# Attention row scores: four single PSUM banks in place of two pairs of banks

**Profiler page.** The page is one execution under the profiler, slowest core; times in us unless marked ns, Lnnn a source line. Parts: engine busy times, 40 slices in busy tenths (PEclk is TensorE's granted clock), DMA queues, the critical chain, the costliest instruction groups (busy, mean ns, idle before and its releaser), DMA issues. The chain is left out here.

```text
span 2967.4 us, 50450 instructions
## 1 busy us (share of the span) xinstructions
PE 2722.6 (92%) x19008; PEld 1932.7 (65%) x19008; DVE 2237.8 (75%) x4415; ACT 1468.1 (49%) x2532; POOL 748.3 (25%) x850
## 2 busy tenths in 40 slices
PE   7968999999999999576899999999999995999998
PEld 4641333333333332254899999999999984999997
DVE  7978788878888886176888888888888863666665
ACT  4542777777777777355322232232222223666664
POOL 4540121212121212264232222322232220111011
PEclk9986999999999999787999999999999997999999
DMA  6875464645464642374444444444445435665663
GB/s 209 271 236 91 80 102 82 101 82 102 82 101 82 101 82 44 112 239 152 91 102 100 100 114 122 106 104 98 98 109 131 108 87 202 210 220 206 220 207 113
DMA packets 349739, 385.89 MB, mean 130 GB/s; under 512 B 18868, under 2 KB 299832, under 8 KB 339000
## 3 DMA queue, kind: packets, MB, share of 16 engines
q1 hardware_dynamic: 349496, 382.67, 50.4%
HBM read 221.91 MB, written 159.91 MB: 129 GB/s over the span
## 5 line engine op out<-in xcount | busy, mean ns | idle before, releaser
L652 DVE CUSTOM_DVE_ANT_0 att_masked_rows<-att_row_ps,att_wide_mask 128x1024 bf16<-128x1024 f32 (+7 forms) x1024 | 726.7, 755 | 188.2 <-PE att_row_ps L726 174.2
L614 ACT ACTIVATE att_probs<-att_col_ps 128x512 f32<-128x512 f32 (+3 forms) x1536 | 667.6, 493 | 298.1 <-PE att_col_ps L748 284.5
L726 PE MATMUL att_row_ps<-att_k,att_q 96*128 96x512 bf16 (+3 forms) x1536 | 440.4, 340 | 71.8 <-DVE att_mx L652 43.9
L1259 PE MATMUL disp_ring<-moe_phi,moe_xfT 128*128 128x128 f32 x4096 | 483.5, 277 | 9.8 <-ACT disp_kept L1226 7.2
L1247 POOL TENSOR_TENSOR disp_probs<-disp_probs,disp_inverse 128x1024 f32<-128x1024 f32 x128 | 301.6, 2356 | 737.4 <-DVE disp_inverse L1183 737.4
L1231 ACT ACTIVATE disp_probs<-disp_probs 128x1024 f32<-128x1024 f32 x128 | 135.3, 1057 | 700.2 <-DVE disp_probs L1167 700.2
L1272 PE MATMUL disp_slots_ps<-disp_probs,moe_xf 128*128 128x128 f32 x4096 | 478.3, 275 | 2.7 <-POOL disp_probs L1247 2.7
L1259 PEld LDWEIGHTS disp_ring<-moe_phi,moe_xfT 128*128 128x128 f32 x4096 | 472.6, 194 | 10.7 <-ACT disp_kept L1226 7.7
L1272 PEld LDWEIGHTS disp_slots_ps<-disp_probs,moe_xf 128*128 128x128 f32 x4096 | 469.9, 192 | 4.6 <-POOL disp_probs L1247 3.1
L748 PE MATMUL att_col_ps<-att_q,att_k 99*128 99x512 bf16 (+3 forms) x1536 | 449.2, 332 | 18.8 <-ACT att_probs L614 18.4
L748 PEld LDWEIGHTS att_col_ps<-att_q,att_k 99*128 99x128 bf16 x1536 | 145.6, 97 | 372.6 <-issue 198.2
(11 more groups left out here) (114 smaller groups left out, 3103.2 us busy)
## 6 DMA issues: line engine op xcount, KB each, us to landing
logits<-disp_kept SPq DMA_DIRECT2D x128, 512.0 KB, 5.3
comb_rows<-logits SPq DMA_DIRECT2D x64, 1024.0 KB, 5.4
parts<-qkv_parts SPq DMA_DIRECT2D x64, 384.0 KB, 2.8
att_q<-parts SPq DMA_DIRECT2D x192, 128.0 KB, 5.1
att_k<-parts SPq DMA_DIRECT2D x192, 128.0 KB, 7.6
v_ones<-qkv_v_ones SPq DMA_DIRECT2D x16, 1024.0 KB, 5.7
att_v<-v_ones SPq DMA_DIRECT2D x32, 512.0 KB, 10.2
att_T<-att_o_sb SPq DMA_DIRECT2D x32, 512.0 KB, 3.1
```

Source lines behind the costliest of these rows:

```text
L614: ins = act.activation(probs[i][:, h, 0:width], col_ps[slot][:, 0:width], ACT.Exp, scale=float(HD) ** -0.5)
L652: ins = dve.tensor_tensor_reduce(masked_rows[slot][:, i * HALF:i * HALF + n], src, wide_mask[:, S - n:S], 1.0, NEG, ALU.add, ALU.max, mx[: ...
L726: ins = pe.matmul(dst, q_rows[g][0:SCORE_ROWS, h, qt * P:(qt + 1) * P], k_rows[g][0:SCORE_ROWS, h, k0:k0 + width], start=True, stop=True)
L1259: ins = pe.matmul(ring[slot][:, b, :], xfT[:, e, b * S + t * P:b * S + (t + 1) * P], phi_sb[:, e, bass.ds(c * P, P)], start=(e == 0), stop ...
```

**Starting point.**

- time, median of three (lowest, highest): 2966.43 us (2965.19, 2968.81)
- profiled execution, time: 2969.1 us
- profiled execution, span: 2967.4 us
- granted TensorE clock, mean: 0.963
- PE busy: 2722.6 us (92%)
- DVE busy: 2237.8 us (75%)
- ACT busy: 1468.1 us (49%)
- row maxima on DVE, first to last start: 224.5 to 1168.4 us

**Reference program.**

```python
def _L0_attn_ref(Q, W_packed, b_packed, W_out, b_out):
    qkv = Q @ W_packed + b_packed
    q, k, v = jnp.split(qkv, 3, axis=-1)
    qh, kh, vh = (heads(q), heads(k), heads(v))
    scores = jnp.einsum('bhqd,bhkd->bhqk', qh, kh) / math.sqrt(HD)
    causal = jnp.tril(jnp.ones((seq, seq), dtype=bool))
    scores = jnp.where(causal, scores, -jnp.inf)
    probs = jax.nn.softmax(scores, axis=-1)
    attn = jnp.einsum('bhqk,bhkd->bhqd', probs, vh)
    joined = attn.transpose(0, 2, 1, 3).reshape(batch, seq, d)
    return joined @ W_out + b_out

x = L0_attn_Q
x = x + _layernorm(_L0_attn_ref(_layernorm(x, axis=-1), ...), axis=-1)
x = x + _layernorm(_L0_ffn_ref(_layernorm(x, axis=-1), ...), axis=-1)
```

**Modification.** Each of the four banks becomes a buffer of its own, with its own pair of semaphores. A row tile of over 512 keys becomes two units: the first 512 keys, which the mask does not reach, are reduced by a plain maximum; the rest are masked and reduced as before, starting from the maximum that the first half left. The halves of one head lie four units apart, on the same bank. Tiles of up to 512 keys are one unit for each head. The matmuls stay the same in number and size, and their order in a round changes only within a row tile. The place of the transposed maxima moves from the fifth of 24 groups to the thirteenth of 48 units.

```diff
@@ -404,7 +404,8 @@
         k_rows = [sb(f"k{g}", [P, QUAD, S], BF16) for g in range(NQUAD)]
         v_ones = [sb(f"v{g}", [P, KT, VW]) for g in range(NQUAD)]
         wide_mask = sb("wide_mask", [P, S], BF16)
-        masked_rows = [sb(f"masked_rows{i}", [P, S], BF16) for i in range(2)]
+        NROW = 4
+        masked_rows = [sb(f"masked_rows{i}", [P, HALF], BF16) for i in range(NROW)]
         gate = sb("gate", [1, 2])
         NPROB = 4
         probs = [sb(f"probs{i}", [P, QUAD, HALF]) for i in range(NPROB)]
@@ -416,7 +417,7 @@
         neg_rest = sb("neg_rest", [P, QUAD * QT])
         shift = sb("shift", [P, SHIFT_ROWS, QUAD * QT], BF16)
         shift_T = sb("shift_T", [SHIFT_ROWS * QUAD * QT, P], BF16)
-        row_ps = [ps(f"row_ps{i}", [P, 2, HALF]) for i in range(2)]
+        row_ps = [ps(f"row_ps{i}", [P, HALF]) for i in range(NROW)]
         NCOL = 3
         col_ps = [ps(f"col_ps{i}", [P, HALF]) for i in range(NCOL)]
         o_ps = ps("o_ps", [P, HALF])
@@ -425,7 +426,7 @@
         v_loaded = sems("v_loaded", NQUAD)
         shift_loaded = sems("shift_loaded", NQUAD)
         ones_ready, ones_copied, gate_open = sem("ones_ready"), sem("ones_copied"), sem("gate_open")
-        row_ready, row_used = sems("row_ready", 2), sems("row_used", 2)
+        row_ready, row_used = sems("row_ready", NROW), sems("row_used", NROW)
         col_ready, col_used = sems("col_ready", NCOL), sems("col_used", NCOL)
         probs_masked, probs_used = sems("probs_masked", NPROB), sems("probs_used", NPROB)
         o_out = sem("o_out")
@@ -437,13 +438,17 @@
 
 
 
-        groups = [(qt, (h,)) for qt in reversed(range(HALF // P, QT)) for h in range(QUAD)]
-        groups += [(qt, (h, h + 1)) for qt in reversed(range(HALF // P)) for h in range(0, QUAD, 2)]
-        NG = len(groups)
-        RING = NG // 2
-        TURN_AT = 4
-        TURNED = (slice(0, SHIFT_ROWS * QUAD * QT), 1, slice(HALF - P // 2, HALF))
-        assert TURN_AT % 2 == 0 and len(groups[TURN_AT][1]) == 1 and (groups[TURN_AT][0] + 1) * P <= 2 * HALF - P // 2
+        units = []
+        for qt in reversed(range(QT)):
+            n = (qt + 1) * P
+            units += [(qt, h, 0, min(n, HALF)) for h in range(QUAD)]
+            if n > HALF:
+                units += [(qt, h, HALF, n - HALF) for h in range(QUAD)]
+        NU = len(units)
+        RING = NU // NROW
+        TURN_AT = 12
+        TURNED = (slice(0, SHIFT_ROWS * QUAD * QT), slice(HALF - P // 2, HALF))
+        assert NROW == QUAD and NU % NROW == 0 and TURN_AT % NROW == 0 and units[TURN_AT][3] <= HALF - P // 2
 
 
         blocks = [(1, kt) for kt in range(KT)] + [(0, kt) for kt in range(KT // 2)]
@@ -475,12 +480,9 @@
                     at += block_columns(k)[2]
                     marks.append(at)
                 at += QUAD * block_columns(kv)[2]
-            columns = [(qt + 1) * P * len(heads) + 64 for qt, heads in groups]
-            out = []
-            for m in marks:
-                done = sum(1 for n in range(2 * NG) if sum(columns[:n // 2]) + columns[n // 2] * (n % 2) / 2 <= sum(columns) * m / at)
-                out.append(done)
-            out[-1] = 2 * NG
+            columns = [width + 32 for _, _, _, width in units]
+            out = [sum(1 for n in range(NU) if sum(columns[:n]) + columns[n] / 2 <= sum(columns) * m / at) for m in marks]
+            out[-1] = NU
             return out
 
         def masked_before(k):
@@ -492,16 +494,8 @@
         GATES = gates_before(NB)
         MASKED = [masked_before(NB + i) for i in range(NPROB)]
 
-        def chunks_of(g):
-            qt, heads = groups[g]
-            n = (qt + 1) * P
-            if len(heads) == 2:
-                return [(heads[i], i, 0, n, i == 1) for i in range(2)]
-            return [(heads[0], 0, 0, HALF, False), (heads[0], 1, HALF, n - HALF, True)]
-
-
-        def use(q, gi):
-            return RING * q + gi // 2
+        def use(q, u):
+            return RING * q + u // NROW
 
         def turn_use(q):
 
@@ -640,18 +634,20 @@
 
             @block.vector
             def _(dve):
-                def reduce_group(q, gi, before):
-                    qt, heads = groups[gi]
-                    n = (qt + 1) * P
-                    slot = gi % 2
-                    dve.wait_ge(row_ready[slot], ONE + use(q, gi) + 1)
-                    if not (isinstance(q, int) and q == 0 and gi < 2):
-                        dve.wait_ge(row_used[slot], ONE + use(q, gi))
-                    for i, h in enumerate(heads):
-                        src = row_ps[slot][:, i, 0:n] if len(heads) == 2 else flat(row_ps[slot][:, :, :])[:, 0:n]
-                        ins = dve.tensor_tensor_reduce(masked_rows[slot][:, i * HALF:i * HALF + n], src, wide_mask[:, S - n:S], 1.0, NEG, ALU.add, ALU.max,
-                                                       mx[:, h, qt:qt + 1])
-                    if before is not None and gi == TURN_AT:
+                def reduce_unit(q, u, before):
+                    qt, h, k0, n = units[u]
+                    slot = u % NROW
+                    out = mx[:, h, qt:qt + 1]
+                    dve.wait_ge(row_ready[slot], ONE + use(q, u) + 1)
+                    if k0 + n < (qt + 1) * P:
+                        ins = dve.tensor_reduce(out, row_ps[slot][:, 0:n], AX.X, ALU.max)
+                    else:
+                        if not (isinstance(q, int) and q == 0 and u < NROW):
+
+                            dve.wait_ge(row_used[slot], ONE + use(q, u))
+                        ins = dve.tensor_tensor_reduce(masked_rows[slot][:, 0:n], row_ps[slot][:, 0:n], wide_mask[:, S - n:S], 1.0,
+                                                       out if k0 else NEG, ALU.add, ALU.max, out)
+                    if before is not None and u == TURN_AT:
 
                         ins = turn_shift(before)
                     ins.then_inc(row_used[slot], 1)
@@ -672,8 +668,8 @@
                 def split_maxima(q):
 
 
-                    dve.wait_ge(row_used[0], ONE + use(q, NG - 2) + 1)
-                    dve.wait_ge(row_used[1], ONE + use(q, NG - 1) + 1)
+                    for i in range(NROW):
+                        dve.wait_ge(row_used[i], ONE + use(q, NU - NROW + i) + 1)
                     step = Steps(dve, dve_step, q * DVE_QUAD, DVE_QUAD)
                     mxf = flat(mx[:, :, :])
                     step.done(dve.tensor_scalar(shift[:, 0, :], mxf, -1.0, None, ALU.mult))
@@ -688,11 +684,11 @@
 
                 dve.memset(ones_rows(0), TWO_ONES).then_inc(ones_ready, 1)
                 dve.wait_ge(ones_ready, ONE + 3)
-                for gi in range(NG):
-                    reduce_group(0, gi, None)
+                for u in range(NU):
+                    reduce_unit(0, u, None)
                 split_maxima(0)
-                for gi in range(NG):
-                    reduce_group(1, gi, (0, 0))
+                for u in range(NU):
+                    reduce_unit(1, u, (0, 0))
                 split_maxima(1)
 
                 def body(b, g, two, three):
@@ -702,8 +698,8 @@
                     if b > 0 and g == 2:
                         invert(b - 1)
                     if two:
-                        for gi in range(NG):
-                            reduce_group(q + 2, gi, before)
+                        for u in range(NU):
+                            reduce_unit(q + 2, u, before)
                         split_maxima(q + 2)
                     elif g == NQUAD - 2:
                         dve.wait_ge(row_ready[0], ONE + turn_use(q + 1) + 1)
@@ -713,22 +709,16 @@
 
             @block.tensor
             def _(pe):
-                def row_chunk(q, g, n):
-
-                    gi, part = n // 2, n % 2
-                    qt, heads = groups[gi]
-                    slot = gi % 2
-                    h, bank, k0, width, last = chunks_of(gi)[part]
-                    if part == 0:
-
-                        pe.wait_ge(row_used[slot], ONE + use(q, gi))
-                    dst = row_ps[slot][:, bank, 0:width]
-                    ins = pe.matmul(dst, q_rows[g][0:SCORE_ROWS, h, qt * P:(qt + 1) * P], k_rows[g][0:SCORE_ROWS, h, k0:k0 + width],
-                                    start=True, stop=True)
-                    if part == 1:
-                        if gi == TURN_AT and not (isinstance(q, int) and q == 0):
-                            ins = turn(q - 1)
-                        ins.then_inc(row_ready[slot], 1)
+                def row_unit(q, g, u):
+
+                    qt, h, k0, width = units[u]
+                    slot = u % NROW
+                    pe.wait_ge(row_used[slot], ONE + use(q, u))
+                    ins = pe.matmul(row_ps[slot][:, 0:width], q_rows[g][0:SCORE_ROWS, h, qt * P:(qt + 1) * P],
+                                    k_rows[g][0:SCORE_ROWS, h, k0:k0 + width], start=True, stop=True)
+                    if u == TURN_AT and not (isinstance(q, int) and q == 0):
+                        ins = turn(q - 1)
```

(7 more changed lines are left out.)

**Effect.** Run time went down by 1.1%.

| | before | after |
|---|---|---|
| time, median | 2967.62 us | 2934.08 us |
| lowest to highest of four | 2965.19 to 2971.71 us | 2931.5 to 2938.29 us |
| profiled span | 2967.4 us | 2929.8 us |
| DVE busy on the page | 2237.8 us | 2286.1 us |
| PE busy on the page | 2722.6 us | 2716.0 us |

The ratio is 0.9887, with a 95% interval of 0.987 to 0.9904: the changed kernel takes 33.5 us less, 28 to 39 us by the interval. (The median before is of the three runs of the table further up and one more.) The 512 added instructions cost VectorE 48.3 us, and the time fell nevertheless.

A forecast was written before the change was run, and what follows sets the result against it. While rows are reduced, TensorE was taken to set the pace, busy 188.81 of 200 us. Terms of -30 + 5 + 3 = -22 us gave 2944 us, range 2905 to 2980 us.

The forecast's parts named there:

- TensorE lets go of 30 us of waits: Row reductions: of 43.9 us that matmuls stood until VectorE had read a pair of banks, some 30 us go.
- VectorE can begin a first half sooner: Row reductions: VectorE, which stood 174.2 us for TensorE, can start before the second half is written; no separate gain given.
- VectorE pays 51 to 100 us for the added instructions: Long rows: 512 added VectorE instructions cost 0.10 us each by issue spacing (51 us), some 0.2 by single durations (100 us).
- the forecast 171 to 182: Row reductions, 224.5 to 1168.4 us: VectorE's busy time rises from 160.7 to 171-182 of 200 us, still below TensorE.
- Two rounds ahead of the loop lose 3 to 6 us: Before the loop, where VectorE alone sets the end: 2/32 of the added 51 to 100 us, 3 to 6 us lost.
- ScalarE takes some 3 us back: TensorE's waits for ScalarE, 16.1 us before: some 3 us more may come back there.
- the sum -30 + 5 + 3 = -22 us: Whole kernel: TensorE's waits gone, loss ahead of the loop, waits for ScalarE; together about 2944 us.
- The way to the other side, VectorE holding TensorE up as often as before: Row reductions: added reductions cost 0.2 us each, 6 us and some 15 us of new stops remain, 2987 us; slower 0.19.

**Why the prediction was right, and which of its terms were not.**

The forecast was 2944 us, 22 us less than before; measured were 2934.08 us, 33.5 us less. The main cause: with pairs of banks, TensorE and VectorE stood for one another in turn; with single banks they do so much less. Within the changed kernel, the hand-over alone put back to twos on both sides, nothing else changed, took 3010.58 us, and by single banks 2934.08 us: 76.5 us. (The waits added for this are instructions too; a weight load that VectorE released begins 42 ns behind the release with them and 43 ns without.) The change pays part of that back through VectorE's added instructions and the order that comes with them, 43 us by the same run against the kernel before (2967.62 us), and 33.5 us remain. Of the 43 us, some 30 may be what as much work of VectorE costs under pairs: the kernel before with 60.4 us of other work added to VectorE took 30.0 us longer, and the run by twos has 61.8 us more of VectorE's busy time than the kernel before (2299.6 against 2237.8 us). The other 13 us may be the new order, whose second halves of 128 to 384 columns leave a ring of four banks partly empty. This split of the 43 us is argued: neither the old order with single banks nor the new order with buffers of two banks was tried.

**TensorE lets go of 30 us of waits.** Right in kind, near in size. The matmuls' wait at the row scores fell from 43.9 to 3.4 us, 40 us. But of the 43.9 us, 8 stood ahead of the attention loop (here from its first output copy to its last), where VectorE sets the end anyway, and 10.8 us of idle time before row products, for which the trace names no cause, stay in the loop. There TensorE's idle time fell by 26.5 us (57.1 to 30.5). Added to that is what the forecast left out: TensorE's busy time there fell by 6.8 us too, with the same matmuls. That the two together, 33.3 us, lie near the 30 is in part luck. Matmuls overlap one another in the trace; when their weight loads stand, they can overlap less and cover more time as busy, although the single ones are no longer. The clearest case is the run with hand-over by twos on VectorE's side alone, where 18.3 of the loop's 33.6 added us stood as busy time: the lengths of its matmuls add up to 2456 us (2458 in the changed kernel), but they cover 872.49 us in place of 854.18.
The weight loads' waits for VectorE tell the story better than the matmuls':

| kernel | time, us | weight loads' wait for VectorE at the row scores, us | matmuls' wait, us |
|---|---|---|---|
| changed | 2934.08 | 91.3 | 3.6 |
| changed, 60 us more work for VectorE | 2950.41 | 109.7 | 15.4 |
| changed, TensorE let in by twos | 2957.03 | 146.8 | 25.5 |
| before | 2967.62 | 167.5 | 44.2 |
| changed, VectorE let in by twos | 2971.73 | 163.6 | 14.0 |
| before, 60 us more work for VectorE | 2998.07 | 209.2 | 65.4 |
| changed, both by twos | 3010.58 | 216.9 | 82.1 |

(Sums of the rows for the maxima and for the copy of the transposed maxima.) The third column follows the times but for one pair that lies 4 us apart; the fourth has one kernel far out of its place (14.0 us at 2971.73 us). The rows of the kernel before:

```profile
PEld att_row_ps L726 <- DVE att_mx L652: 154.8, 260, 1.7
...
PEld att_row_ps L726 <- DVE att_shift_T L663: 12.7, 31, 1.1
```

By these rows the weight loads stood for VectorE as often after the change as before it (300 and 291 stops), but half as long each time: 0.30 us in place of 0.58. That fits a release after one bank's reduction in place of a pair's.
The Trainium skill, page "Perfetto Trace Analysis", section "Identifying the Most-Contended Engine", says that the busy share of matmuls is not a good measure of how close TensorE is to its peak, because matmuls are pipelined, and names the share of the peak FLOP rate and the busy share of the weight loads instead. These traces agree on the first: the same 5942 matmuls were busy 854.18 us in one kernel and 872.49 us in another. The waits of the weight loads, which the table uses, are not the page's measure.

**VectorE can begin a first half sooner.** The forecast named this and gave it no price of its own. It is the larger side: undone alone it cost 37.7 us (2971.73 us), against 23.0 us for TensorE's side alone (2957.03 us). VectorE's wait for TensorE fell from 174.2 to 100.0 us with the change, and rose again to 135.2 us when it had to see two banks written.
The Trainium skill, page "Perfetto Trace Analysis", section "Optimizing Tensor Performance", advises that independent groups of matmuls rotate through the banks so that reading one overlaps the next; the changed kernel and the same kernel with its hand-over by twos rotate over the same four banks, and the 76.5 us between them show that the grain of the semaphores belongs to it.

**VectorE pays 51 to 100 us for the added instructions.** Near the low end: 48.3 us on the page (2286.1 against 2237.8), 94 ns each. The spacing of successive instructions, not their single durations, gave the size: a reduction starts while the one before it ends, so that 896 columns lasted 1.08 us and took 1.01 us of the engine's time. VectorE's busy time of 177.90 us in 200 lies inside the forecast 171 to 182, at 4% more work. The 94 ns are not one added instruction alone: the second half starts from a maximum in a tile, which takes some 60 ns more than a constant (last section). Back to back, a whole row of 1024 columns took 1.15 us to the next instruction, its two halves 0.60 and 0.67 us, so 0.12 us more.
The Trainium skill, page "VectorE: DVE Perf Modes", section "The TRN2 errata — SBUF-src ops pay a fixed extra latency per instruction", gives, for a single copy between SBUF tiles, a measured fixed term of about 150 cycles at 0.96 GHz, some 156 ns. Carried over to a reduction that reads PSUM, an estimate by it is 1223 ns for 1024 columns, and the trace shows 1221 ns for one masked reduction; but in succession the added ones cost 94 ns.

**Two rounds ahead of the loop lose 3 to 6 us.** Too much: the loop begins 0.6 us later. VectorE is busy 2.2 us more in these rounds (49.24 against 47.09 us), but its first reduction starts at 223.95 in place of 224.46 us, and the later ones follow with fewer gaps (1.3 us idle in all, against 2.8). By twos on both sides the loop began at 304.8 us, 5.9 us later than after the change.

**ScalarE takes some 3 us back.** Not seen in the matmuls: over the whole of attention their waits for it were 18.4 us before and 17.7 us after. The weight loads' waits for it rose from 110.0 to 122.4 us; what of that is in the time was not separated.

By the profiles the sum -30 + 5 + 3 = -22 us was in fact -26.5 - 6.8 + 0.6 = -32.7 us, beside -33.5 us of the medians: TensorE's idle time fell 3.5 us less than claimed (what ScalarE took back lies within it), 6.8 us of busy time that had no term, and losses ahead of the loop and at ScalarE of 0.6 us in place of 8.

**The way to the other side, VectorE holding TensorE up as often as before.** As often, by the weight loads (300 stops against 291), but for half as long; and the added reductions cost 94 ns in place of 0.2 us. VectorE's work still counts. With 60.2 us more work VectorE is busy 188.74 of 200 us, and 16.3 us of it are seen: 4.2 us ahead of the loop, 14.7 us in it (by the profiled executions, which differ by 18.9 us). That VectorE is below TensorE's share does not make its work free; it costs a quarter of itself with single banks and half of itself with pairs.

**What to carry to other kernels.**

When two engines hand a ring of buffers to each other, count the semaphores as well as the buffers: the same four banks were 76.5 us faster when each was given and taken alone, and each side of the hand-over had its own share. More instructions on the receiving engine can pay for that as long as it has room; price them by the spacing of successive instructions. For stalls of TensorE read the waits of its weight loads too, since the busy time of overlapping matmuls may contain the stall.

**What the runs showed of the hardware that was not expected.**

A masked reduction that starts from a maximum in a tile is slower than one that starts from a constant: 746 against 687 ns at 512 columns, 612 against 552 at 384 in the groups of the changed kernel, 60 ns each. Back to back the difference stays: 0.67 against 0.61 us from one to the next at 512 columns. The plain reduction of 512 columns lasts 682 ns, hardly less than the masked one from a constant.
